# Squaring and inverting part of the distance weights on other engines, and re-ordering the value products and turns of an attention stage

### What is the reference?

```python
def _shepards_mha(Q, K, V):          # 16 heads of width 8, 256 tokens
    q2 = jnp.sum(Q * Q, axis=-1, keepdims=True)
    k2 = jnp.sum(K * K, axis=-1, keepdims=True)
    sq = q2 + jnp.swapaxes(k2, -1, -2) - 2.0 * jnp.einsum('bhqd,bhkd->bhqk', Q, K)
    dist = jnp.sqrt(jnp.maximum(sq, 0.0))
    W = (SHEP_EPS + dist) ** (-SHEP_P)                      # SHEP_P = 2
    W = W / (SHEP_EPS + jnp.sum(W, axis=-1, keepdims=True))
    return jnp.einsum('bhqk,bhkd->bhqd', W, V)
...
A = _shepards_mha(Q, K, V)
O = (G * A).transpose(0, 2, 1, 3).reshape(b, t, d)
x = _layernorm(X + O @ W_out.T + b_out + x)
x = _layernorm(x + moe(x))           # 8 experts, best 2, silu(x W1) * (x W3) W2
```

### What was edited?

A third part, the first key tile of heads 14 and 15 (512 columns), leaves the logarithm and exponential. ScalarE squares it (with eps as bias) ahead of its table load, GpSimd multiplies the two heads, VectorE takes the reciprocal (256 columns), and GpSimd multiplies back. GpSimd also multiplies back heads 0 and 1, which VectorE did. TensorE turns group 1 ahead of applying group 0, turns group 0 behind the earlier halves of group 3, and turns group 2 behind the last halves; the residual's products and fewer idle ones stand before group 1. GpSimd's pieces 3, 4 and 5 of the experts' weights move: piece 3 behind the last division, 4 and 5 behind the routing weights.

```diff
--- before.py
+++ after.py
@@ -107,7 +107,7 @@
             ctx_p den xb r1 stats1 std1 rstd1 x1 x1T_p x1T x1T_dve logits0_p logits0 y_p chain0 shifted0 exp0 picked0 coef0
             z_dve z_two z_one z_one_pool z_act r2_p r2 stats2 std2 std3 rstd2 rstd3 xc x2 x2T_p x2T x2T_dve q2_p k2_p selections squares lanes_high keys_high
             lanes_low norms_p norms_high norms slots_p vg_p values gates slots_act slots_dve d_p u u_act dist logd
-            w inverse w_pool w_dve avT_p avT avT_act av_p rden1 o0 o oT_p oT oT_act out_p xb0 xb1 stats4 centred4 std4 rstd4 x3 x3_act
+            w third inverse w_pool avT_p avT avT_act av_p rden1 o0 o oT_p oT oT_act out_p xb0 xb1 stats4 centred4 std4 rstd4 x3 x3_act
             x3T_p x_high x_low x3T x3T_act logits1_p logits1 chain1 shifted1 exp1 picked1 cw w_high_act w_high_pool w_low
             gu_p silu h down_p y stats5 centred5 std5 rstd5 stored result result_act""".split()
         s = {n: c.enter_context(nc.semaphore("s_" + n)) for n in names}
@@ -179,13 +179,14 @@
             w = phase.enter_context(nc.sbuf_tensor("sb_w", [P, HEADS, TILES * SEQ], F32))
             slots = phase.enter_context(nc.sbuf_tensor("sb_slots", [P, GROUPS, 2, SEQ], F32R))
             product = phase.enter_context(nc.sbuf_tensor("sb_product", [P, 2, TILES * SEQ], F32))
+            third_product = phase.enter_context(nc.sbuf_tensor("sb_third_product", [P, SEQ], F32))
         RING = 6
 
 
         ROUTE, DOWN = 5, 2
 
         BUSY_FRONT = [11, 3, 3, 1, 1, 1]
-        BUSY = [12, 6, 2, 4, 2, 14, 8, 2, 16, 12, 16, 5, 9, 2, 2]
+        BUSY = [12, 6, 2, 4, 2, 14, 8, 2, 16, 12, 9, 5, 9, 2, 2]
         silu, h = ([sb(f"{n}{i}", [P, SEQ]) for i in range(RING)] for n in ("silu", "h"))
         gathered = sb("gathered", [REST, E // GATHER, SEQ])
         y = sb("y", [P, TILES, D])
@@ -199,7 +200,7 @@
         qk_banks, norms_bank, vg_bank = bank[0:2], bank[2], bank[0]
         d_pairs = [psum[:, i:i + 2, :] for i in (0, 4, 2, 6)]
         first_slots, slot_banks = (bank[4], bank[5]), {1: bank[6], 2: bank[7], 3: bank[3]}
-        avT_banks, av_banks, last_banks = bank[2:5], (bank[3], bank[1], bank[7], bank[4]), (bank[5], bank[2])
+        avT_banks, av_banks, last_banks = bank[2:5], (bank[7], bank[1], bank[2], bank[4]), (bank[5], bank[3])
         oT_banks, out_banks, x3T_banks = (bank[1], bank[3]), (bank[6], bank[0]), bank[1:3]
         gu_banks, down_banks = bank[0:4], bank[4:8]
         r3 = [b[:, 0:D] for b in out_banks]
@@ -207,6 +208,8 @@
         HIGHS_ACT = (0,)
 
         ORDER = (1, 0, 2, 3)
+
+        third = w[:, HEADS - 2:HEADS, 0:SEQ]
 
         def slots_of(g, side):
 
@@ -342,6 +345,9 @@
             pool.wait_ge(s["xb0"], 1)
             pool.tensor_tensor(xb1[:], x2[:], xb0[:], ALU.add).then_inc(s["xb1"], 1)
 
+            def multiply_back(both, inverse, columns):
+                pool.tensor_tensor(both, both, inverse.unsqueeze(1).to_broadcast([P, 2, columns]), ALU.mult).then_inc(s["w_pool"], 1)
+
             def first_heads():
 
                 for n, pair in enumerate((1, 0)):
@@ -354,9 +360,14 @@
                     pool.wait_ge(s["w_pool"], 3 * n + 2)
                     pool.tensor_tensor(product[:, pair, :], w[:, 2 * pair, :], w[:, 2 * pair + 1, :], ALU.mult
                                        ).then_inc(s["w_pool"], 1)
+                pool.wait_ge(s["third"], 1)
+                pool.tensor_tensor(third_product[:], third[:, 0, :], third[:, 1, :], ALU.mult).then_inc(s["w_pool"], 1)
                 pool.wait_ge(s["inverse"], 1)
-                pool.tensor_tensor(w[:, 2:4, :], w[:, 2:4, :], product[:, 1, :].unsqueeze(1).to_broadcast([P, 2, TILES * SEQ]), ALU.mult
-                                   ).then_inc(s["w_pool"], 1)
+                multiply_back(w[:, 2:4, :], product[:, 1, :], TILES * SEQ)
+                pool.wait_ge(s["inverse"], 2)
+                multiply_back(w[:, 0:2, :], product[:, 0, :], TILES * SEQ)
+                pool.wait_ge(s["inverse"], 3)
+                multiply_back(third, third_product[:], SEQ)
 
 
             def remainders(piece):
@@ -374,13 +385,12 @@
             for piece in range(3):
                 remainders(piece)
             first_heads()
-            pool.wait_ge(s["w_dve"], 1)
-            for piece in range(3, 6):
-                remainders(piece)
+            pool.wait_ge(s["o"], GROUPS)
+            remainders(3)
             pool.wait_ge(s["shifted1"], 1)
             pool.tensor_tensor(route[1]["exps"][:], euler[:], route[1]["shifted"][:], ALU.pow).then_inc(s["exp1"], 1)
             pool.wait_ge(s["cw"], 1)
-            for piece in range(6, PIECES):
+            for piece in range(4, PIECES):
                 remainders(piece)
 
         @block.scalar
@@ -479,10 +489,10 @@
                 nc.scalar.activation(w[:, HEADS - 2 + i, :], w[:, HEADS - 2 + i, :], ACT.Sqrt).then_inc(s["dist"], 1)
 
 
-            runs = (w[:, 4:8, :], w[:, 8:12, :], w[:, 12:16, 0:SEQ], w[:, 12:16, SEQ:2 * SEQ])
+            runs = (w[:, 4:8, :], w[:, 8:12, :], w[:, 12:14, 0:SEQ], w[:, 12:16, SEQ:2 * SEQ])
 
             def logs(i):
-                act.wait_ge(s["dist"], (4, 6, 9, 9)[i])
+                act.wait_ge(s["dist"], (4, 6, 7, 9)[i])
                 part = runs[i]
                 nc.scalar.activation(part, part, ACT.Ln, bias=eps[:, 0:1]).then_inc(s["logd"], 1)
 
@@ -492,6 +502,8 @@
                     nc.scalar.activation(part, part, ACT.Exp, scale=-2.0).then_inc(s["w"], 1)
 
             act.wait_ge(s["set"], 4)
+            act.wait_ge(s["dist"], PAIRS + 1)
+            nc.scalar.activation(third, third, ACT.Square, bias=eps[:, 0:1]).then_inc(s["third"], 1)
             act.preload_act_table_set("natural_log_exp_and_others")
             for i in range(len(runs) + 1):
                 if i < len(runs):
@@ -699,9 +711,8 @@
             values_and_gates()
             dve.wait_ge(s["w_pool"], 6)
             nc.vector.reciprocal(product[:, 0, :], product[:, 0, :]).then_inc(s["inverse"], 1)
-            dve.wait_ge(s["inverse"], 2)
-            nc.vector.tensor_tensor(w[:, 0:2, :], w[:, 0:2, :], product[:, 0, :].unsqueeze(1).to_broadcast([P, 2, TILES * SEQ]), ALU.mult
-                                    ).then_inc(s["w_dve"], 1)
+            dve.wait_ge(s["w_pool"], 7)
+            nc.vector.reciprocal(third_product[:], third_product[:]).then_inc(s["inverse"], 1)
             gather(0)
 
 
@@ -718,8 +729,8 @@
                 nc.vector.tensor_tensor(o[:, :, lanes], o0[:, g], gates[:, :, lanes], ALU.mult).then_inc(s["o"], 1)
 
             dve.wait_ge(s["gates"], 1)
+            divide(0)
             gather(1)
-            divide(0)
             gather(2)
             for n in range(1, GROUPS):
                 divide(n)
@@ -978,14 +989,15 @@
                         weights = w[:, head if g else head ^ 1, kt * SEQ:(kt + 1) * SEQ]
                         last = mm(avT_banks[g][i * SLOT:(i + 1) * SLOT, 0:SEQ], values[:, kt, head, :], weights,
                                   start=kt == 0, stop=kt == TILES - 1, tile_position=(0, i * SLOT))
-                last.then_inc(s["avT_p"], 1)
+                return last
 
             def apply_last(kt, t):
 
                 for i in range(PER_GROUP):
                     head = (GROUPS - 1) * PER_GROUP + i
+                    inverted = kt == 0 and head >= HEADS - 2
                     at = kt * SEQ + t * P
-                    last = mm(last_banks[t][i * SLOT:(i + 1) * SLOT, 0:P], values[:, kt, head, :], w[:, head, at:at + P],
+                    last = mm(last_banks[t][i * SLOT:(i + 1) * SLOT, 0:P], values[:, kt, head, :], w[:, head ^ 1 if inverted else head, at:at + P],
                               start=kt == 0, stop=kt == TILES - 1, tile_position=(0, i * SLOT))
                 return last
 
@@ -1002,33 +1014,33 @@
             keep_busy(BUSY[8], 1)
             pe.wait_ge(s["dist"], PAIRS)
             keep_busy(BUSY[8], 1)
-            for i in range(2):
-                pe.wait_ge(s["logd"], i + 1)
-                keep_busy(BUSY[9 + i], 1)
+            pe.wait_ge(s["logd"], 1)
+            keep_busy(BUSY[9], 1)
+            pe.wait_ge(s["logd"], 2)
             pe.wait_ge(s["values"], 1)
             pe.wait_ge(s["gates"], 1)
+            pe.wait_ge(s["xb1"], 1)
+            for t in range(TILES):
+                mm(r3[t], ident, xb1[:, t, :], start=True, stop=False)
+            keep_busy(BUSY[10], 1)
             pe.wait_ge(s["w"], 1)
-            apply(1)
-            pe.wait_ge(s["xb1"], 1)
-            for t in range(TILES):
-                mm(r3[t], ident, xb1[:, t, :], start=True, stop=False)
-            pe.wait_ge(s["w_pool"], 7)
-            pe.wait_ge(s["w_dve"], 1)
-            apply(0)
+            apply(1).then_inc(s["avT_p"], 1)
             turn_back(0)
+            pe.wait_ge(s["w_pool"], 9)
+            apply(0).then_inc(s["avT_p"], 1)
             pe.wait_ge(s["w"], 2)
-            apply(2)
+            apply(2).then_inc(s["avT_p"], 1)
```

(35 more changed lines are left out.)

### What did one profiled run look like?

How to read it: one execution, slowest core, us unless ns; L and a number is a source line. 1 busy time by engine, 2 the same in 40 slices (tenths; PEclk the granted TensorE clock), 3 DMA queues, 4 the chain that set the end, 5 groups by cost and what they waited for, 6 DMA issues and landing times.

```text
span 88.2 us, 1704 instructions; the slowest of 8 cores (87.7 to 88.2 us)
## 1 busy us (share of the span) xinstructions
PE 77.8 (88%) x613; PEld 62.0 (70%) x613; DVE 61.8 (70%) x184; ACT 54.4 (62%) x93; POOL 42.7 (48%) x53
## 2 busy tenths in 40 slices
PE   4999999999799878993899888899999999999910
PEld 3658897568557546782665446499999999999900
DVE  2384675897766999995994775678676466376790
ACT  5156576777563999999999973663333323333630
POOL 6500304060089989999908970048499980000000
PEclk9999999999999955599999999999999999999999
DMA  1789999999700000000000000000000000000002
GB/s 25 175 217 295 254 374 318 348 347 370 277 32 0 0 0 7 0 0 0 0 0 0 0 7 0 0 0 4 0 7 0 0 0 4 0 0 7 0 0 60
DMA packets 2247, 6.89 MB, mean 78 GB/s; under 512 B 381, under 2 KB 1021, under 8 KB 2110
## 3 DMA queue, kind: packets, MB, share of 16 engines
q1 hardware_dynamic: 2094, 6.71, 24.3%
q10 hardware_dynamic: 144, 0.07, 0.3%
HBM read 6.65 MB, written 0.13 MB: 77 GB/s over the span
## 4 chain that ended last, share of the span: by engine, by line
PE 61%; ACT 27%; DVE 7%; issue 2%; DVEq 0%; ACTq 0%
PE bank L1098 11%; PE bank L806 9%; ACT sb_w L470 8%; ACT sb_w L487 7%; PE bank L1051 6%; PE bank L1052 6%; PE bank L1050 6%; ACT sb_w L492 5%; PE bank L880 4%; PE bank L809 2%; PE bank L898 2%; ACT L495 1%; PE bank L946 1%; DVE sb_stats L536 1%; PE bank L828 1%
## 5 line engine op out<-in xcount | busy, mean ns | idle before, releaser
L806 PE MATMUL bank<-sb_idle_high 128*128 128x256 bf16 x137 | 21.2, 307 | 3.2 <-ACT sb_w L487 1.7
L806 PEld LDWEIGHTS bank<-sb_idle_high 128*128 128x128 bf16 x137 | 14.7, 110 | 7.6 <-ACT sb_w L487 2.3
L522 ACT ACTIVATE sb_silu<-bank 128x256 f32<-128x256 f32 x22 | 8.4, 384 | 16.1 <-PE bank L1052 15.7
L371 POOL TENSOR_TENSOR sb_gu_low<-sb_gu_raw,sb_gu_high 128x512 fp32r<-128x512 f32 x11 | 14.1, 1281 | 0.8
L1050 PE MATMUL bank<-sb_x_high,sb_gu_high 128*128 128x256 f32 x42 | 13.3, 317 | 0.0
L1098 PE MATMUL bank<-sb_down_raw,sb_h 128*128 128x128 f32 (+1 forms) x88 | 13.2, 274 | 0.0
L780 DVE TENSOR_TENSOR sb_h<-bank,sb_silu 128x256 f32<-128x256 f32 (+2 forms) x23 | 9.3, 408 | 5.2 <-ACT sb_silu L522 5.1
L1052 PE MATMUL bank<-sb_x_high,sb_gu_low 128*128 128x256 f32 x42 | 11.7, 279 | 0.0
L1051 PE MATMUL bank<-sb_x_low,sb_gu_high 128*128 128x256 f32 x42 | 11.7, 279 | 0.0
L1098 PEld LDWEIGHTS bank<-sb_down_raw,sb_h 128*128 128x128 f32 (+1 forms) x88 | 11.6, 190 | 0.0
L369 POOL CAST sb_gu_high<-sb_gu_raw 128x512 fp32r<-128x512 f32 x10 | 6.2, 615 | 3.8 <-DVE sb_w L703 2.4
(11 more groups left out here) (218 smaller groups left out, 152.7 us busy)
## 6 DMA issues: line engine op xcount, KB each, us to landing
sb_gu_raw<-w_gu SPq DMA_DIRECT2D x3, 768.0 KB, 11.4
sb_down_raw<-w_down SPq DMA_DIRECT2D x1, 1536.0 KB, 18.5
sb_w_exp<-w_exp SPq DMA_DIRECT2D x1, 512.0 KB, 6.9
sb_gu_raw<-w_gu SPq DMA_DIRECT2D x1, 512.0 KB, 14.8
sb_front<-front SPq DMA_DIRECT2D x1, 384.0 KB, 8.3
sb_rows<-rows SPq DMA_DIRECT2D x1, 264.0 KB, 5.1
sb_sel_norms_raw<-sel_norms SPq DMA_DIRECT2D x1, 260.0 KB
sb_sel_lanes_raw<-sel_lanes SPq DMA_DIRECT2D x1, 256.0 KB, 7.8
```

Of the source, the lines that this page charges most:

```text
L371: pool.tensor_tensor(gu_low[:, lanes], gu_raw[:, lanes], gu_high[:, lanes].bitcast(F32), ALU.subtract).then_inc(s["w_low"], 1)
L522: nc.scalar.activation(silu[u % RING][:], gu_banks[u % 4][:, 0:SEQ], ACT.Silu).then_inc(s["silu"], 1)
L806: mm(bank[at][:, 0:SEQ], idle_high[:, 0:P], idle_high[:], start=True, stop=True)
```

### How fast was the old version?

| what | before |
|---|---|
| time, median of 3 runs | 89.94 us (89.92 to 90.18) |
| the profiled execution: its own time, its span | 89.89 us, 88.2 us |
| busy: PE, DVE, ACT, POOL | 77.8, 61.8, 54.4, 42.7 us |
| chain that ended last: PE, ACT, DVE | 61%, 27%, 7% of the span |
| granted clock of TensorE, mean of the slowest core | 0.961 |

### What did the forecast say?

Bound first by ScalarE's weights, then by the TensorE-ScalarE-VectorE hand-over; TensorE's third turn finishes at 51.84 us, two 0.73 us divisions end at 53.34, 0.15 later than before. Predicted 90.1 us, range 89.75 to 90.45.

### Faster or slower?

Run time went up by 1.1%.

The changed kernel takes 90.88 us (median of 6 runs, 90.68 to 90.92) against 89.93 us (6 runs, 89.77 to 90.18): ratio 1.0108, 95% interval 1.0094 to 1.0122. It is slower by 0.95 us. In nearly every execution of the first four experiments, and of the kernel before beside them, some cores of one die or of both were held at a lower clock, so these runs are read by the slowest core of each die that was not (an undisturbed die), and the last two, on a chip whose cores 0 to 3 show 0.93 to 0.95 even with the kernel before, mainly by cores 4 to 7.

The account below looks back on a forecast made before the run.

Parts of the forecast that it names:

- the 0.6 us that it gave the new square: On ScalarE: the added square of 512 columns was put at 0.6 us.
- The sum for the cores that did not fall: From TensorE's turns through VectorE's last two divisions: they end at 53.34 us, 0.15 us later than before.
- TensorE's queue of products and turns: TensorE, turning from 47.5 us: groups, halves and turns issue back to back, third turn reached at 51.38, finished at 51.84.
- the last weights: ScalarE's last weights at 50.7 us; if they alone set the end, divisions finish at 52.95 and time is 89.7.
- the new reciprocal: VectorE's added reciprocal of 256 columns ends at 47.0 us; only then is the first gathered group copied out (0.48 us).
- the 1.50 of the forecast: VectorE's third and fourth divisions: start only once the third turn finishes at 51.84 us, 0.73 us each, end at 53.34.
- ScalarE's gain: ScalarE: half of one logarithm and one exponential saves 0.43 us each, square costs 0.6; last weights 0.26 us earlier.
- The turn of group 2 behind the last halves: TensorE's third turn, queued after the last halves: reached at 51.38 us, finished at 51.84, holding back the third division.
- The named way to clearly slower: GpSimd's weights piece under the layer norm or longer multiplication back holds VectorE or TensorE 0.3 us: 90.4 us; slower overall 0.31.

Follow-up runs that it names:

- the first four experiments: Changed kernel, gap filled: 88.30 us; kernel before, gap widened at its front: 88.13; changed, two turns as before: 89.08; changed, third part out: 88.27 (slowest cores).
- the last two: Kernel before with the square alone: ratio 1.0152; the same with 8 more idle products at the front of the gap: ratio 1.0108.

### Why was the prediction wrong?

It said 90.1 us, no measurable change; measured were 90.88 us against 89.93, slower by 0.95.

**The step that was missing: TensorE's clock.** The prediction added durations as the trace of before showed them, all at full clock in this stretch, and asked only when the engines hand over to each other. It did not ask what the 0.6 us that it gave the new square would do to TensorE, which does nothing for 1.3 to 1.8 us (the gap) until ScalarE has the first logarithm. That is the main cause. ScalarE's square, ahead of the table load, delays the first logarithm by 0.81 us, and the gap grows to as much as 2.73 us. On some cores (12 of 48 in six executions) the granted clock then falls from 1.00 to 0.50, the 1.2 GHz level, on the profiled one from 43.1 to 46.5 us, and the metric takes the slowest core. Measured from the end of ScalarE's last root, the first group's products start after 8.94 us on the profiled core that fell (46.83 less 37.89) and after 7.87 us on one that did not (45.52 less 37.65). Of these 1.07 us, 0.76 are left at VectorE's last division, which ends 16.06 us behind the last root against 15.30.

How much of the 0.95 us is the fall can only be bounded, since another core becomes the slowest when none falls. In the six executions the slowest core took 88.98 us on average and the slowest of those that did not fall 88.55: 0.4 us. On another chip, the changed kernel with two turns put back (falls on 11 of 24 cores) took 89.08 us by the slowest cores of its dies and with eight more idle products in the gap (no fall) 88.30: 0.8 us, of which the turns are 0.07. So the fall is 0.4 to 0.7 us. The 0.20 us below is on every core, and where the rest lies was not traced.

Three runs show the cause. With 8 idle products more in that gap, no core of 24 had the lower clock, and the slowest cores needed 88.30 us against 88.05 of the kernel before. The kernel before with nothing but the square added had the fall on three of the eight profiled cores, with 16.74 to 17.44 us from the last root to the last division instead of 15.91; with the square and the 8 idle products, on none of the eight, with 15.90 to 15.91 us throughout, and the slowest of cores 4 to 7 stayed at 88.8 to 89.1 us in four executions, against 89.8 to 90.3 in four of five without them.

By the Trainium skill, TensorE: Matmul & The Clock Gate, section "What's actually happening", the array's clock passes a gate that is set by how busy TensorE has been of late, on a schedule that does not restart with the kernel. The traces agree: the earlier rise of the clock, behind a dip that every kernel here has, comes anywhere from 35.3 to 38.8 us on cores that do the same work up to there, and on the five profiled cores with a later fall it had come at 35.9 to 36.3 us. So the same program loses on some cores and not on others, and a change must be judged by the worst.

**Neither the length of the gap nor its end alone was shown to be the rule.** The kernel before with nine idle products fewer, its gap widened at the front, had gaps of 2.74 to 2.90 us on four profiled cores and full clock behind them; these ended at 41.0 to 41.2 us, on cores whose clock had risen at 36.1 to 36.4. The five profiled cores that fell, in three kernels, had gaps of 2.63 to 2.73 us that ended at 41.7 to 42.1. But in its executions without a trace the widened gap seems to have lowered the clock too, on six of 40 cores: five stand apart at 0.884 or 0.885 where the next is at 0.896, one at 0.942 where the next is at 0.952. So it seems to depend on where the gap lies behind each core's own earlier rise, and a gap made longer at either edge may be hit. This was not tried further.

**The sum for the cores that did not fall: right in direction, 0.05 us short, partly by luck.** The prediction had the last division 0.15 us later, held by TensorE's queue of products and turns and not by the last weights. Seven cores show 15.29 to 15.31 us against 15.08 to 15.11, so 0.20. TensorE's queue was as long as forecast: 3.91 us from its first turn to its third (47.20 to 51.11), forecast 3.88. But what it started from was wrong. The first group was to wait in VectorE for the new reciprocal, so that the first turn came 9.41 us behind the last root. The reciprocal was done by then: VectorE waited 0.27 us for TensorE's products, which ScalarE's late weights had moved from 7.15 to 7.87 us behind the last root, a delay that the sum did not have. The first turn came at 9.55 us. And the third and fourth division together took 1.36 us from their start, at 13.93 us, instead of the 1.50 of the forecast from 13.75, so that two errors of 0.18 and 0.14 us nearly cancel. With the third part taken out, 0.15 us of the 0.20 is left, but TensorE then waits 0.45 us for GpSimd, which multiplies group 0's weights in 2.37 us where VectorE took 1.23; in the changed kernel GpSimd is done 0.33 us before TensorE starts group 0. How the 0.20 divides over the late weights and the turn put ahead of group 0 was not tried.

**ScalarE's gain was mis-sized.** Forecast were last weights 0.26 us earlier; they come 0.04 earlier (12.83 against 12.87 us behind the last root). The two halved instructions gave 0.43 us each as said: the logarithm 1.14 to 0.71, the exponentials together 2.08 to 1.65. The square cost 0.81 instead of 0.6: 0.72 for itself and 0.09 of waiting for the last root, where the table load had followed at once. A root of 512 columns, which has no bias tile, takes 0.61; the square has one. By the Trainium skill, ScalarE: Activation LUTs, section "What ACT_TABLE_LOAD costs", each [128,1] pointer operand adds about 93 ns to an instruction; the trace comes near, 0.72 us with the bias against 0.61 without.

**The turn of group 2 behind the last halves was not a price.** With the turns of groups 0 and 2 put back where they were, cores that did not fall needed 15.35 to 15.38 us, 0.07 more than with the new order. VectorE's two last divisions do run back to back, but ScalarE's copies of the last group start earlier, 13.37 us behind the last root against 13.60.

**The named way to clearly slower was wrong in its mechanism.** It was that GpSimd's piece of weights under the layer norm, or its longer multiplication back, costs another 0.3 us. The stretch of the layer norm takes 4.29 us before and 4.30 after, and on the seven profiled cores that did not fall TensorE went from its first turn to group 0 without waiting for the multiplication.

### What carries over to other kernels?

When a change delays an engine that TensorE waits for, look at the stretch in which TensorE does nothing until then, and at the granted clock of every core, not of one: here 0.81 us of delay cost 0.76 us more on a quarter of the cores, and the kernel's time is that of the slowest. With eight idle products in that stretch no core of 24 fell. And behind a fall each idle product is itself a price: on a core that fell, sixteen took 3.28 us instead of 1.92.

### What did the runs show of the hardware?

The fall shows late and unevenly. In the changed kernel the clock was still full when the products came back and fell 1.0 us into them (42.08 to 43.1 us), so keeping busy after the gap did not save it. Gaps of 2.74 to 2.90 us that ended at 41.0 to 41.2 us had no fall behind them on four profiled cores, and gaps of 2.63 to 2.73 us that ended at 41.7 to 42.1 us had one on five. A fall also comes with the moment of the earlier rise: a core whose clock rose at 36.3 us fell, and one of the same execution whose clock rose at 36.6 us, with a gap of 2.49 us, did not. Why the earlier rise comes at 35.3 us on one core and at 38.8 on another was not tried.
